# Attention kernel with row sums: one sum of key tiles an image instead of two, later divisions, and some transfers held back

### What is the reference?

```python
# x: (104, 128, 16, 16) = 4 samples x 26 images, 128 channels, 256 positions
x = x + attention(group_norm(x))      # layer 0
x = x + sweeps(group_norm(x))         # layer 1

def attention(x):                     # 4 heads of 32 channels
    q = xt @ wq.T + bq                # of the image itself
    k, v = kv @ wk.T + bk, kv @ wv.T + bv     # of its 3 or 4 neighbours, 256 keys each
    scores = einsum("btqhd,btkhd->bthqk", qh, kh) / sqrt(32)   # + mask
    attn = softmax(scores, axis=-1)
    return einsum("bthqk,btkhd->btqhd", attn, vh) @ w_out.T + b_out

def sweeps(x):                        # down, up, right, left, 15 dependent steps each
    new = cur + relu(conv1d(prev, w)) # 9 taps along the line
```

### What was edited?

1. The first eleven images get one sum of all their tiles instead of two sums. Its product with ones stands in slot 12 of the image. GpSimd makes the additions, but for the images 0 to 9 with eight tiles VectorE adds the eighth tile, in slot 11.
2. For these eleven images the two reciprocals, the division, the projection, the residual and its statistics each come two slots later (`LATER`), and the three stages of the second normalisation's tables go from slots 97, 99, 101 to 99, 101, 103.
3. The queue of SyncE waits at slot 4 until the stacked maxima of image 1 have landed, so the transfers it would issue from slot 4 on come later; the load of the first sweep's weights goes from slot 8 to slot 16.

```diff
+SUMS_AT, LAST_ADD_AT = 12, 11
 INVERT_AT, DIVIDE_AT, PROJECT_AT, Y_AT, Y_STATISTICS_AT = (11, 12), 13, 14, 15, 16
+LATER = 2
-Y_STAGE_SLOTS = (97, 99, 101)
+Y_STAGE_SLOTS = (99, 101, 103)
+ROWS_FIRST_SLOT = 4
 def sum_groups(p):
     tiles = range(2 * len(KEYS[p]))
     if p < OWN - 2:
-        return [(tiles[0:4], POOL), (tiles[4:], POOL)]
+        return [(tiles, POOL)]
...
         if _adder != NONE:
-            _slot, _place = _slot + 2, len(_used) % S_RING
+            _slot, _place = max(_slot + 2, 8 * _p + SUMS_AT if _p < OWN - 2 else 0), len(_used) % S_RING
             for _u in _tiles[1:]:
-                ADDITIONS[_adder][8 * _p + _u + 1] = (UNIT0[_p] + _u, _place, _u == _tiles[1],
-                                                      _used[-S_RING], _added[_adder])
+                _sum_by, _at = (_adder, _added[_adder]), 8 * _p + _u + 1
+                if _p < OWN - 3 and _u == 7:
+
+                    _adder, _at = VECTOR, 8 * _p + LAST_ADD_AT
+                ADDITIONS[_adder][_at] = (UNIT0[_p] + _u, _place, _u == _tiles[1], _used[-S_RING], _sum_by)
...
 def query_at(s, after):
-    p, r = divmod(s - after, 8)
-    return p if r == 0 and live(p) else None
+    due = [p for p in range(OWN) if s == 8 * p + after + (LATER if p < OWN - 2 else 0)]
+    return due[0] if due else None
...
-                engine.wait_ge(s_add[adder], before)
+                engine.wait_ge(s_add[before[0]], before[1])
...
+                if s == ROWS_FIRST_SLOT:
+
+                    sp.wait_ge(s_mk[1], 16)
...
-                if s == 8:
+                if s == 16:
                     sp.dma_start(w_first[:, :], w_sweep[:, 0, :]).then_inc(s_w, 16)
```

### What did one profiled run look like?

The page is one execution under the profiler, slowest core; times in us unless marked ns, Lnnn a source line. Parts: engine busy times, 40 slices in busy tenths (PEclk is TensorE's granted clock), DMA queues, the critical chain, the costliest instruction groups (busy, mean ns, idle before and its releaser), DMA issues.

```text
span 404.8 us, 13025 instructions; the slowest of 8 cores (400.8 to 404.8 us)
## 1 busy us (share of the span) xinstructions
PE 387.4 (96%) x5480; PEld 308.9 (76%) x5480; DVE 310.1 (77%) x874; ACT 155.6 (38%) x325; POOL 187.6 (46%) x166
## 2 busy tenths in 40 slices
PE   7996988999999999999999998999999989999997
PEld 3565866777777777777776655989999989999996
DVE  3999874888888788797998976666666666667665
ACT  1882655664666666475465777200000000000000
POOL 8400264884988999779686020122211101114442
PEclk9999796999999999999999999999999999999999
DMA  7378486133222322223100004000000000000111
GB/s 190 136 185 219 143 230 168 41 93 104 68 95 90 83 66 77 70 66 106 41 2 2 3 2 163 16 4 2 4 4 3 2 4 3 3 2 8 56 51 66
DMA packets 14341, 27.04 MB, mean 67 GB/s; under 512 B 1690, under 2 KB 10090, under 8 KB 14154
## 3 DMA queue, kind: packets, MB, share of 16 engines
q1 hardware_dynamic: 14246, 26.19, 22.3%
q10 hardware_dynamic: 36, 0.02, 0.0%
HBM read 16.78 MB, written 9.31 MB: 64 GB/s over the span
## 4 chain that ended last, share of the span: by engine, by line
PE 79%; DVE 12%; issue 3%; ACT 3%; DMA 3%; SPq 1%; DVEq 0%; ACTq 0%
PE ps_t L1223 14%; PE ps_t L1019 12%; PE ps_m L1223 12%; PE ps_o L1223 10%; PE ps_m L1005 10%; PE ps_o L1149 10%; DVE row_max L804 4%; PE ps_o L1044 2%; PE ps_o L1165 2%; PE ps_k L1080 1%; DMA qstack<-max_rows 1%; DVE stats L798 1%; DVE sums L518 1%; DMA cst<-small_dram 1%; PE ps_k L1181 1%
## 5 line engine op out<-in xcount | busy, mean ns | idle before, releaser
L804 DVE TENSOR_REDUCE row_max<-ps_m 128x1 f32<-128x512 f32 x208 | 122.4, 637 | 30.0 <-PE ps_m L1005 29.4
L703 ACT ACTIVATE probs<-ps_t 128x512 f32<-128x512 f32 x177 | 96.6, 594 | 70.3 <-PE ps_t L1019 68.0
L518 POOL TENSOR_TENSOR sums<-probs 128x1024 f32<-128x1024 f32 x23 | 54.6, 2375 | 78.8 <-ACT probs L703 78.7
L518 POOL TENSOR_TENSOR sums<-sums,probs 128x1024 f32<-128x1024 f32 x36 | 85.7, 2379 | 5.2
L1019 PE MATMUL ps_t<-qstack,kstack 98*128 98x256 f32 x354 | 82.2, 315 | 2.6 <-DMA qstack<-max_rows 2.3
L1005 PE MATMUL ps_m<-kstack,qstack 96*128 96x256 f32 x384 | 83.4, 299 | 0.3
L1019 PEld LDWEIGHTS ps_t<-qstack,kstack 98*128 98x128 f32 x354 | 56.4, 194 | 22.6 <-issue 11.2
L1005 PEld LDWEIGHTS ps_m<-kstack,qstack 96*128 96x128 f32 x384 | 62.4, 198 | 3.5 <-DVE row_max L804 1.9
L612 POOL COPY state<-before 128x104 f32<-128x104 f32 x44 | 12.1, 274 | 104.9 <-DVE before L969 104.9
L1149 PE MATMUL ps_o<-probs,v 128*32 128x256 f32 x768 | 52.7, 390 | 0.0
L1223 PE MATMUL ps_o<-before,w_pairs 128*64 128x91 f32 x960 | 47.7, 241 | 0.0
(11 more groups left out here) (144 smaller groups left out, 458.4 us busy)
## 6 DMA issues: line engine op xcount, KB each, us to landing
parts_of_k_and_q<-parts SPq DMA_DIRECT2D x29, 256.0 KB, 2.8
kstack<-parts_of_k_and_q SPq DMA_DIRECT2D x17, 256.0 KB, 3.5
qstack<-parts_of_k_and_q SPq DMA_DIRECT2D x12, 256.0 KB, 3.7
kstack<-parts_of_k_and_q SPq DMA_DIRECT2D x17, 128.0 KB, 3.5
x_all<-x_dram SPq DMA_DIRECT2D x4, 512.0 KB, 8.2
w_later<-sweep_dram SPq DMA_DIRECT2D x1, 1728.0 KB, 8.0
qstack<-parts_of_k_and_q SPq DMA_DIRECT2D x12, 128.0 KB, 3.4
out_dram<-out_cols SPq DMA_DIRECT2D x3, 416.0 KB, 2.4
```

The costliest lines, as they stand in the source:

```text
L518: engine.tensor_tensor(sums[:, place, :], first, probs[:, tile % P_RING, :], ALU.add).then_inc(s_add[adder], 1)
L703: nc.scalar.activation(probs[:, n % P_RING, 512 * half:512 * half + 512], score_bank(2 * n + half)[0][:, :], ACT.Exp, scale=SCALE).then_in ...
L804: vec.tensor_reduce(row_max[:, p % 2, w, half:half + 1], ps_m[m % M_RING][:, 0:n * L], AX.X, ALU.max).then_inc(s_mr, 1)
```

### What were the times without the change?

| what | value |
|---|---|
| time, median of 3 runs | 407.27 us (405.08 to 408.05) |
| the profiled execution's own time | 406.58 us |
| its span, slowest core (core 1) | 404.8 us |
| spans of the eight cores | 400.8 to 404.8 us |
| TensorE busy | 387.4 us (96%) |
| VectorE busy | 310.1 us (77%) |
| GpSimd busy | 187.6 us (46%) |
| ScalarE busy | 155.6 us (38%) |
| chain of waits: TensorE, VectorE, DMA | 79%, 12%, 3% |

### What happened to the run time?

Run time went up by 1.7%.

The changed kernel takes 413.9 us (median of 4 runs, 413.43 to 415.22) against 407.5 us before: ratio 1.0173, 95% interval 1.0145 to 1.02. It is slower.

A forecast was written before the change was run, and what follows sets the result against it. The prediction took TensorE to set the pace in the attention stage. From 407.3 us it took 4.7 us (products) and 3 us (stall) and added 1.5 us: 401.1, predicted time 401.0 us, range 397.5 to 405.5.

The forecast's parts named there:

- 1.5 us charged for what is added: Attention stage: VectorE's additions (7.1 us, mostly hidden), GpSimd's additions and the earlier-needed bank together cost 1.5 us.
- TensorE sets the pace, so time taken from it comes off the end: Attention stage: one row-sum product instead of two in the first eleven images takes off 11 x 0.43 = 4.7 us.
- An addition on VectorE costs 1.18 us and hides in VectorE's 2 us of slack an image: Six images: VectorE additions of 1.18 us each, 7.1 us in all, mostly hidden in about 2 us spare an image.
- GpSimd's extra additions fit its slack and the later slots are free: Attention stage: GpSimd gains one addition only in four short images and one full image, inside its slack; reciprocals move later.
- The bank made free one slot before its use costs some tenths an image: Attention stage: the bank's result comes one slot before the product two images on needs it, perhaps some tenths an image.
- The stall at the start of image 1, 3 us: Start of image 1: held-back transfers land the stacked maxima sooner, bringing core 1 near cores 3 and 4; 3 us less.
- strongest counter-argument: Attention stage: held transfers pile up (+4 us), VectorE's additions delay row maxima (+7.1 us); about 413.5 us; chance of slower 0.07.

### Why was the prediction wrong?

The forecast was 401.0 us, from TensorE's work taken away (4.7 us), a stall taken away (3 us) and 1.5 us charged for what is added. Measured were 413.9 us against 407.5 us. The main cause is the single sum: it puts VectorE on TensorE's path. With two sums an image again and all else of the change kept, the kernel took 406.25 us (ratio to before 1.0007); with the single sum 413.9 us (ratio 1.0173). It does so in two places: at VectorE's additions in six images, about 5.6 us, and at the end of the attention stage, about 4 us.

**TensorE sets the pace, so time taken from it comes off the end: this step failed.** It was read from windows of a whole image, where TensorE was busy 15.34 of 15.40 us. That says who paces the old order, and nothing of the new one. Eleven products of 0.43 us did go (the profile counts eight matmuls and eight weight loads for each, 88 fewer of both in all, where the forecast speaks of four and four), and nothing came off. On core 6, TensorE's busy time went from 385.5 to 386.1 us; with image 10 and the table stages put back it was 382.2 us, and there the clock stays at 1.00 at the end of the stage, where the changed kernel's falls (below). In six images the one product that is left waits for VectorE: TensorE's idle time for that is 4.4 us in six waits on the slowest core, where before there was none. The three short images after the first (six key tiles each) have no VectorE addition and gained nothing either: these three steps took 42.6 us with the single sum and 41.7 us with two sums, the later divisions in both. For the first of these steps, the chain of waits of one core shows why: the single sum's product stands in a stretch that TensorE sets, while two sums have no product there.

**An addition on VectorE costs 1.18 us and hides in VectorE's 2 us of slack an image: this step failed.** In the profile before, VectorE's additions of 1.18 us ran with GpSimd nearly idle. The new ones run while GpSimd adds almost without a pause, and took 1.9 us (five of six; one took 2.55 us). And the slack was an average over an image; the addition stands in one slot, behind two row maxima (1.2 us) and two maxima reductions (0.25 us), with its user due in the next slot. With the six additions replaced by six products on TensorE, the six steps went from 97.6 to 94.6 us, the same on every core: 3.0 us back net. With the 2.6 us that the products cost (an estimate, six times 0.43 us), the additions themselves had cost about 5.6 us. The whole kernel went from 413.9 us (kernel before in the same session: 407.5) to 410.1 us (kernel before: 406.5).

**GpSimd's extra additions fit its slack and the later slots are free: this step failed at the end of the stage.** Image 10's sum of eight tiles was all GpSimd's. It pushed GpSimd's sums of the sweeps' weights back by 2 us, beside the first VectorE addition of image 11. On the slowest core this addition took 2.25 us instead of 1.2 us; TensorE waited 2.68 us and ran behind it at a mean granted clock of 0.66 in a 5 us window. The table stages moved as well, and a step of one with 11 columns, now beside another GpSimd addition, took 2.13 us instead of 0.17 us. With image 10 and the table stages put back alone the kernel took 409.2 us, 4.7 us less (3.7 us by the ratios). Part of this is owed to the later slots alone: with two sums in all images, putting back image 10's divisions and the tables took the kernel from 406.25 to 405.2 us. With the end put back and the additions taken off VectorE it took 406.36 us: the two costs add, within about 1 us.

**The bank made free one slot before its use costs some tenths an image: of the right order.** With the held-back transfers and the later divisions of images 0 to 9 alone, the six full steps took 94.6 us instead of 93.7 us, 0.15 us each; the three short steps took 0.4 us less, and image 10 0.5 us more. The kernel took 405.2 us against 402.5 us with the transfers alone, more than these steps show; part of the rest was a lower granted clock on two cores late in the sweeps (0.81 in a window of 20 us), whose cause stays open.

**The stall at the start of image 1, 3 us: right in its mechanism, and somewhat larger.** The held-back transfers alone gave 402.49 us against 406.5 us, ratio 0.9911 (0.9883 to 0.9938), 4.0 us. Core 1 no longer waited and kept its clock at 1.00. Nothing was lost behind them: the later steps are the same as before within 0.1 us.

The forecast's strongest counter-argument gave about 413.5 us, close to the 413.9 us measured, but by luck. It had the held-back transfers cost 4 us, and they gave 4 us. It had the VectorE additions cost 7.1 us by late row maxima; this was the right worry, but the additions cost about 5.6 us by TensorE's wait for the sum itself. The crowded end, about 4 us, was not in it.

### What carries over to other kernels?

Slack is a matter of the slot, not of the image: before giving an engine one more instruction, add up what it already does between the arrival of its input and the moment its user is due. An addition that shares its time with GpSimd's additions has to be priced from a row where both run, not from one where GpSimd is idle; hidden only in an engine's average slack, it can cost more than the work that it saves elsewhere. And when one change has three parts, try the smallest alone: here the held-back transfers were worth 0.9%, and the other parts hid it.

### What did the runs show of the hardware?

- VectorE's addition of two 128x1024 float32 tiles takes 1.16 to 1.23 us with GpSimd idle and 1.89 to 2.55 us in the six places beside GpSimd's, whose own grows from 2.38 to as much as 3.17 us.
- Which engine pays goes by who starts first. At one place of the changed kernel VectorE's addition and GpSimd's sum of 128x512 weights start within 0.23 us of each other on all eight cores. Where GpSimd's started first (two cores), it took 1.3 us and VectorE's 2.25 us; where VectorE's started first (six cores), it took 1.3 us and GpSimd's 2.24 us.
- A small VectorE instruction is not spared: one of 128x11 elements, 0.17 us elsewhere, took 2.13 us and ended within 0.03 us of the GpSimd addition beside it. The Trainium skill's page "SBUF — State Buffer", section "SBUF: two separate sides", calls the ports that VectorE shares with GpSimd an exclusive lock, not a split of bandwidth. With this the trace agrees.
- Row maxima, which read PSUM, were not slowed: 637 ns on the mean before and after, though GpSimd was busy for 17 us more.
- A small transfer can suffer from big ones: the 8 KB of stacked maxima took 5.71 us to land on core 1 beside the transfers now held back, and TensorE waited 2.3 us for it; with them held back that core's wait is gone from the trace.
